# First norm and the projection to Q and K as one pipeline over chunks

## The chip, the cores and the metric

The kernel runs on one core of one Trainium2 chip. The metric is the device time of one execution in microseconds (us); the kernel before takes 4406.68 us, the median of three runs from 4405.6 to 4408.85. A program written in Bass gives each engine its own list of instructions (TensorE: PE, VectorE: DVE, ScalarE: ACT, GpSimd: POOL, SyncE: SP, which here issues DMAs), in the order of the code; engines wait for each other by semaphores alone.

## The reference

Four residual layers run over 4096 tokens of width 256. The change lies in the front of the first:

```
def _layernorm(x, axis=-1, eps=1e-05):
    m = jnp.mean(x, axis=axis, keepdims=True)
    v = jnp.var(x, axis=axis, keepdims=True)
    return (x - m) / jnp.sqrt(v + eps)
...
q = _rope(proj(Wq, bq), e)          # proj: x @ W.T + b, 16 heads of 16
k = _rope(proj(Wk, bk), e)
v = proj(Wv, bv)
att = jnp.where(causal, q @ k.T / 4, -inf);  y = softmax(att) @ v
x = x + y @ Wo.T + bo
```

Behind it come a mixture of 64 experts (8 per token), a state space layer (Mamba) and a mixture of 8 small experts, each with its norm ahead. As the reference applies it, the rotation multiplies value and bias by one factor per token and column, cos + sin; the kernel gets that factor as a table `rope`.

## The kernel before, in words

x lies transposed in SBUF: `x_t` is 128 partitions by 2 halves (KD) by 4096 tokens, so a mean over the width is a sum over partitions. Tokens go in 8 chunks (NCH) of 512 (CH).

`layernorm` (L83) is a stage of its own. SyncE loads x in eight slices (L119). TensorE takes means of all chunks with a 128x128 matrix of 1/256 (L136), VectorE subtracts (L163), ScalarE squares (L178). The variances of four chunks are collected as four rows of one PSUM bank (L143, weights 128x4), so that one Sqrt (L182) and one reciprocal (L167) do for four chunks; a matmul with 4 rows of weights (L151) spreads a chunk's row over 128 partitions, and VectorE multiplies (L171).

`project_qk` (L185) is the next stage, and starts when all of that is done. It first loads weights, biases and the rope table (L215 to L219). Per chunk c there are four steps j: Q and K, two halves each. A step is two f32 matmuls (L249), bias and rope (`value`, L264), the high bf16 part (`high`, L287), what is left (`less_high`, L270), its bf16 part (`middle`, L291), the third part on GpSimd (L239), and three DMAs that store six blocks of 128x512 bf16, parts repeated, to `qk_rows` in DRAM (L228). Buffers are one per step j; `high` of the next chunk waits until the stores of this chunk's step j have landed. All engines run a hardware loop over c.

`attention` (L310) follows. Before its first score it needs V of the first four tiles (L990, from the normed x that stays in SBUF), which waits for six constants (L1107) and V's weights; among the six is a memset of three rows of `k_rows` on VectorE (L749). GpSimd clears the rest of these rows (L627). SyncE issues in program order: two constants, V's weights, four loads for the tail (L590 to L593), then ten pairs of row loads (`load_rows`, L534 and L536).

Stages are separated by a barrier: `Stage.__exit__` clears the semaphores and lets all engines meet (L65, L66). The order within a stage is what is written; no scheduler moves anything.

## Time and profile before

| | us |
|---|---|
| median of 3 runs | 4406.68 |
| the profiled execution | 4412.75 |
| its span, first to last instruction | 4411.0 |
| TensorE busy | 3800.8 |
| VectorE busy | 2989.2 |
| ScalarE busy | 2359.5 |
| GpSimd busy | 2261.8 |

The profile is of one execution. The span begins with its first instruction; 1.75 us lie around it. The profile gives for every instruction its start, its length and its line in the code, and for every idle time which engine's instruction (or which DMA) ended it. [...] Ends of matmuls are modelled; starts are measured.

The stages, by their first instruction: norm 0.8 us, projection to Q and K 54.89 us, attention 146.99 us. The rest, from 170 us to the end, holds attention itself (to about 1950 us), the experts (to about 2870 us), the state space layer and the small experts.

### The profile page before, as it was taken

How to read it: one execution, taken by the hardware profiler on the slowest of the kernel's cores; microseconds unless marked ns; L12 is line 12 of the kernel's file. 1: busy time of each engine (PE TensorE's matmuls, PEld its weight loads, DVE VectorE, ACT ScalarE, POOL GpSimd, SP SyncE). 2: the span in 40 equal slices, each digit the busy share in tenths (PEclk: the TensorE clock that was granted, in tenths of full speed). 3: DMA queues.
4: the chain of work that ended last, by engine and by line, in shares of the span. 5: the costliest groups of instructions: out<-in, count | busy, mean ns of one | idle time of the engine just before them, and what ended most of it. 6: DMA issues, size and time to landing. Idle time of an engine off the chain costs nothing. (4 is left out here: it accounts for less than half of the span.)

```text
span 4411.0 us, 61379 instructions
## 1 busy us (share of the span) xinstructions
PE 3800.8 (86%) x19906; PEld 1928.2 (44%) x19906; DVE 2989.2 (68%) x3917; ACT 2359.5 (53%) x4824; POOL 2261.8 (51%) x2624
## 2 busy tenths in 40 slices
PE   8699999999999999953999999968677777776699
PEld 2333333333333333313988888833233333332266
DVE  5567788788878878823433333347498999999743
ACT  4477777777777777741443333336344444444243
POOL 2434553543322222216777777785576777776400
PEclk8899999999999999976999999979788999998899
DMA  5632232231121122114999999954111111111000
GB/s 184 187 96 74 67 89 57 70 79 47 48 73 52 40 70 57 42 36 138 340 329 327 323 327 323 294 227 167 64 36 38 43 43 43 43 42 42 24 30 24
DMA packets 239648, 511.40 MB, mean 116 GB/s; under 512 B 48525, under 2 KB 118051, under 8 KB 233100
## 3 DMA queue, kind: packets, MB, share of 16 engines
q1 hardware_dynamic: 195676, 422.92, 30.5%
q0 software_dynamic: 39056, 76.24, 5.7%
q10 hardware_dynamic: 4608, 8.39, 0.5%
q8 instruction: 161, 2.64, 0.3%
q14 instruction: 147, 1.20, 0.1%
HBM read 411.17 MB, written 104.60 MB: 117 GB/s over the span
## 5 line engine op out<-in xcount | busy, mean ns | idle before, releaser
L764 DVE TENSOR_REDUCE attn_part_max<-attn_score_q 128x2 f32<-128x1024 f32 (+1 forms) x1152 | 1298.2, 1162 | 307.0 <-PE attn_score_q L1007 204.0
L906 ACT ACTIVATE attn_prob<-attn_score 128x512 f32<-128x512 f32 (+3 forms) x2304 | 1158.6, 566 | 394.2 <-PE attn_score L1045 390.0
L1045 PE MATMUL attn_score<-attn_q_rows,attn_k_rows 99*128 99x512 bf16 (+3 forms) x2304 | 746.3, 365 | 4.1 <-ACT attn_prob L906 4.1
L1924 POOL TENSOR_TENSOR mb_gain<-mb_dtx,mb_b_row 128x2048 f32<-128x2048 f32 x128 | 579.1, 4525 | 285.6 <-DVE mb_h L1970 268.9
L1970 DVE TENSOR_TENSOR_SCAN mb_h<-mb_decay,mb_last,mb_gain 128x512 f32<-128x512 f32 x512 | 617.9, 1266 | 81.9 <-ACT mb_decay L1854 29.6
L1063 PE MATMUL attn_acc<-attn_prob,attn_v_all 128*32 128x512 f32 (+3 forms) x4608 | 623.6, 569 | 4.9 <-DVE attn_part_max L764 4.1
L1854 ACT ACTIVATE mb_decay<-mb_dt,mb_a_col 128x512 f32<-128x512 f32 x512 | 349.8, 686 | 422.4 <-DVE mb_h L1970 419.1
L1782 PE MATMUL mb_ps_y<-mb_ch,mb_ident 128*128 128x512 f32 x1024 | 555.0, 694 | 1.9 <-DVE mb_ch L1978 1.9
L1007 PE MATMUL attn_score_q<-attn_k_rows,attn_q_rows 96*128 96x512 bf16 x1792 | 534.8, 379 | 11.5 <-DVE attn_v_all L755 5.9
L1045 PEld LDWEIGHTS attn_score<-attn_q_rows,attn_k_rows 99*128 99x128 bf16 x2304 | 216.5, 97 | 648.7 <-ACT attn_prob L906 414.8
L1297 PE MATMUL exp_ps_h<-exp_x_k,exp_w_gu 128*128 128x128 f32 x3840 | 483.7, 276 | 0.0
L1297 PEld LDWEIGHTS exp_ps_h<-exp_x_k,exp_w_gu 128*128 128x128 f32 x3840 | 456.7, 193 | 0.1
L1261 DVE TENSOR_TENSOR exp_h_a<-exp_act_a,exp_ps_h 128x128 f32<-128x128 f32 x320 | 92.2, 288 | 452.3 <-ACT exp_act_b L1233 449.6
L659 POOL TENSOR_SCALAR_AFFINE_SELECT attn_prob<-attn_prob 128x128 f32<-128x128 f32 x512 | 131.2, 292 | 502.8 <-ACT attn_prob L906 502.4
L1208 POOL DMA_INDIRECT y_rows<-exp_y,exp_to_row x320 | 325.3, 1016 | 98.9 <-issue 73.1
L1202 POOL DMA_INDIRECT exp_rows<-x_rows,exp_from_row x320 | 309.4, 967 | 105.7 <-issue 85.8
L1782 PEld LDWEIGHTS mb_ps_y<-mb_ch,mb_ident 128*128 128x128 f32 x1024 | 231.6, 226 | 261.9 <-issue 254.7
L1978 DVE TENSOR_TENSOR mb_ch<-mb_h,mb_ps_c 128x2048 f32<-128x2048 f32 x128 | 292.8, 2287 | 11.4 <-issue 0.4
L1774 PE MATMUL mb_ps_c<-mb_c_part,mb_sel 96*128 96x512 bf16 x128 | 54.5, 426 | 282.4 <-DVE mb_ch L1978 280.6
L1232 ACT ACTIVATE exp_act_a<-exp_ps_h 128x128 f32<-128x128 f32 x320 | 88.7, 277 | 388.9 <-PE exp_ps_h L1297 383.0
L730 POOL DMA_INDIRECT slot_meta<-attn_meta,attn_slot x256 | 250.8, 980 | 67.6 <-issue 55.1
L1007 PEld LDWEIGHTS attn_score_q<-attn_k_rows,attn_q_rows 96*128 96x128 bf16 x1792 | 172.9, 98 | 165.0 <-DVE attn_part_max L764 12.1
(274 smaller groups left out, 4930.2 us busy)
## 6 DMA issues: line engine op xcount, KB each, us to landing
exp_w_gu<-in_gate_up SPq DMA_DIRECT2D x320, 512.0 KB
csin_got<-y_rows SPq DMA_DIRECT2D x32, 1024.0 KB
mb_b_row<-b_rows SPq DMA_DIRECT2D x128, 256.0 KB
exp_w_dn<-in_down SPq DMA_DIRECT2D x320, 64.0 KB
num_rows<-attn_acc_sb SPq DMA_DIRECT2D x128, 128.0 KB
attn_half<-num_rows SPq DMA_DIRECT2D x32, 512.0 KB, 6.1
qk_rows<-qkv_part SPq DMA_DIRECT2D x32, 384.0 KB
attn_q_rows<-qk_rows SPq DMA_DIRECT2D x128, 96.0 KB
```

The source lines that it names most:

```text
L764: dve.tensor_reduce(part_max[:, p % PART_RING, 2 * a:2 * a + 2, q:q + 1], score_q[:, item % 2, :, 0:width], AX_X, ALU.max).then_inc(max_ta ...
L906: act.activation(prob[:, s % 2, r, lo:CH], score[:, item % 3, lo:CH], ACT.Exp, scale=DH ** -0.5).then_inc(score_taken, 1)
L1007: mm = pe.matmul(out, lhs, k_rows[0:ROWS, k0:k0 + CH], start=True, stop=True)
L1045: pe.matmul(score[:, item % 3, lo:CH], k_rows[0:ROWS + 3, k0:k0 + P], q_rows[0:ROWS + 3, p % Q_RING, lo:CH], start=True, stop=True).then_i ...
L1063: mm = pe.matmul(acc[32 * r:32 * r + 32, lo:CH], v_all[:, 4 * q + r, c:c + 32], prob[:, s % 2, r, lo:CH], start=(q == 0 and j > 0), stop=( ...
L1202: pool.indirect_dma_start(out=rows[:, t % RING, :], out_offset=None, in_=xn_dram, in_offset=bass.IndirectOffsetOnAxis(from_row[:, t:t + 1], 0)
L1208: pool.indirect_dma_start(out=yt_dram, out_offset=bass.IndirectOffsetOnAxis(to_row[:, t:t + 1], 0), in_=y[:, t % RING, :], in_offset=None, ...
L1297: mm = pe.matmul(ps_h[:, u, m * P:(m + 1) * P], w_gu[:, v, at:at + P], x_k[:, u, k, :], start=(k == 0), stop=(k == KD - 1))
L1782: mm = pe.matmul(ps_y[:, m, :], ident[:], ch[:, g % 2, m, :], start=(n == 0), stop=(n == NS - 1))
L1854: act.activation(decay[:, i % 2, :], dt[:, c % 2, m, :], ACT.Exp, scale=a_col[:, m, n:n + 1]).then_inc(decay_ready, 1)
L1924: pool.tensor_tensor(gain[:, g % 2], dtx[:, c % 2], b_row[:, g % RING, :].unsqueeze(1).to_broadcast([P, KI, CH]), ALU.mult).then_inc(gain_ ...
L1970: dve.tensor_tensor_scan(h[:, m, :], decay[:, i % 2, :], gain[:, g % 2, m, :], last[:, n, m:m + 1], ALU.mult, ALU.add).then_inc(h_ready, 1)
```

## The change

One function, `norm_project_qk`, takes the place of `layernorm` and `project_qk`. It is one stage and one loop over chunks, written out: while chunk c is projected, the mean, the squares, the variance and 1 / std of chunk c + 1 are made between its steps. The variance comes from the same matrix of 1/256 as the mean, so that it stands on all 128 partitions at once; ScalarE makes 1 / std as exp(-0.5 * ln(var + eps)), out of PSUM and back into it. Mean and variance use one PSUM bank in turn, `moment`; each step of the projection has a bank of its own. SyncE loads x's first slice, then weights and biases, then x and rope slice by slice. The table of ScalarE's functions is loaded once ahead of all.

```diff
-def layernorm(nc, name, w, x_t, y_t, x_dram=None):
...
-def project_qk(nc, xn, w, qk_dram):
...
+def norm_project_qk(nc, w, x_t, xn, qk_dram):
+    steps = [(w_, m) for w_ in range(2) for m in range(KD)]
+    J = len(steps)
+    with Stage(nc, "qkv") as s:
         ones = s.sb("ones", [P, P])
         eps = s.sb("eps", [P, 1])
+        sq = s.sb("sq", [P, KD, CH])
...
+        val = s.sb("val", [P, J, CH])
+        rest = s.sb("rest", [P, J, CH])
+        part = s.sb("part", [P, J, 3, CH], BF16)
+        moment = s.ps("moment", [P, CH])
+        rstd = s.ps("rstd", [P, CH])
+        ps = s.ps("ps", [P, J, CH])
+        x_loaded = [s.sem(f"x_loaded{c}") for c in range(NCH)]
+        rope_loaded = [s.sem(f"rope_loaded{c}") for c in range(NCH)]
...
+        def cols(c):
+            return slice(c * CH, (c + 1) * CH)
         with s.block() as block:
             @block.sync
             def _(sp):
+                def load_x(c):
+                    sp.dma_start(x_t[:, :, cols(c)], w["x"][:, :, cols(c)]).then_inc(x_loaded[c], 16)
+                def load_rope(c):
+                    sp.dma_start(rope[:, cols(c)], w["rope"][:, cols(c)]).then_inc(rope_loaded[c], 16)
+                load_x(0)
+                for dst, name in ((w_qk[:, 0], "wq"), (b_qk[:, 0], "bq"), (w_qk[:, 1], "wk"), (b_qk[:, 1], "bk")):
+                    sp.dma_start(dst, w[name]).then_inc(loaded, 16)
+                load_rope(0)
+                for c in range(1, NCH):
+                    load_x(c)
+                    load_rope(c)
+                for c in range(NCH):
                     for j, (which, m) in enumerate(steps):
+                        sp.wait_ge(low_ready, c * J + j + 1)
                         for first, n, a in Q_RUNS:
                             src = (part[:, j, a:a + 1, :].to_broadcast([P, n, CH]) if which == 0 else part[:, j, 0:n, :])
+                            sp.dma_start(qk_dram[which, first:first + n, m * P:(m + 1) * P, cols(c)].rearrange("b p t -> p b t"),
+                                         src).then_inc(stored[j], 16)
+                for j in range(J):
+                    sp.wait_ge(stored[j], 48 * NCH)
             @block.gpsimd
             def _(pool):
+                pool.memset(ones[:], 1.0 / D).then_inc(const_ready, 1)
+                pool.memset(eps[:], EPS).then_inc(const_ready, 1)
+                for c in range(NCH):
+                    for j in range(J):
+                        pool.wait_ge(mid_ready, c * J + j + 1)
+                        pool.tensor_tensor(part[:, j, 2, :], rest[:, j, :], part[:, j, 1, :], ALU.subtract).then_inc(low_ready, 1)
             @block.tensor
             def _(pe):
+                def means(c):
+                    pe.wait_ge(x_loaded[c], 16)
+                    if c >= 1:
+                        pe.wait_ge(log_ready, c)
+                    for k in range(KD):
+                        mm = pe.matmul(moment[:], ones[:], x_t[:, k, cols(c)], start=(k == 0), stop=(k == KD - 1))
+                    mm.then_inc(mean_ready, 1)
+                def variance(c):
+                    pe.wait_ge(squared, c + 1)
+                    for k in range(KD):
+                        mm = pe.matmul(moment[:], ones[:], sq[:, k, :], start=(k == 0), stop=(k == KD - 1))
+                    mm.then_inc(var_ready, 1)
+                def project(c, j):
+                    which, m = steps[j]
+                    if j == 0:
+                        pe.wait_ge(normed, c + 1)
+                    if c >= 1:
+                        pe.wait_ge(val_ready, (c - 1) * J + j + 1)
+                    for k in range(KD):
+                        mm = pe.matmul(ps[:, j, :], w_qk[:, which, k, m * P:(m + 1) * P], xn[:, k, cols(c)], start=(k == 0),
+                                       stop=(k == KD - 1))
+                    mm.then_inc(ps_ready, 1)
+                pe.wait_ge(const_ready, 2)
+                means(0)
+                variance(0)
                 pe.wait_ge(loaded, 16 * 4)
+                for c in range(NCH):
+                    more = c + 1 < NCH
+                    project(c, 0)
+                    if more:
+                        means(c + 1)
+                    project(c, 1)
+                    project(c, 2)
+                    if more:
+                        variance(c + 1)
+                    project(c, 3)
             @block.vector
             def _(dve):
+                def center(c):
+                    dve.wait_ge(mean_ready, c + 1)
+                    for k in range(KD):
+                        ins = dve.tensor_tensor(xn[:, k, cols(c)], x_t[:, k, cols(c)], moment[:], ALU.subtract)
+                    ins.then_inc(centered, 1)
+                def normalise(c):
+                    dve.wait_ge(rstd_ready, c + 1)
+                    dve.wait_ge(squared, c + 1)
+                    dve.tensor_tensor(xn[:, :, cols(c)], xn[:, :, cols(c)], rstd[:].unsqueeze(1).to_broadcast([P, KD, CH]),
+                                      ALU.mult).then_inc(normed, 1)
                 def value(c, j):
                     which, m = steps[j]
+                    dve.wait_ge(ps_ready, c * J + j + 1)
+                    dve.wait_ge(rope_loaded[c], 16)
+                    if c >= 1:
+                        dve.wait_ge(high_ready, (c - 1) * J + j + 1)
+                        dve.wait_ge(rest_ready, (c - 1) * J + j + 1)
+                    dve.scalar_tensor_tensor(out=val[:, j, :], in0=ps[:, j, :], scalar=b_qk[:, which, m:m + 1], in1=rope[:, cols(c)],
+                                             op0=ALU.add, op1=ALU.mult).then_inc(val_ready, 1)
                 def less_high(c, j):
+                    dve.wait_ge(high_ready, c * J + j + 1)
+                    if c >= 1:
+                        dve.wait_ge(low_ready, (c - 1) * J + j + 1)
+                        dve.wait_ge(mid_ready, (c - 1) * J + j + 1)
                     dve.tensor_tensor(rest[:, j, :], val[:, j, :], part[:, j, 0, :], ALU.subtract).then_inc(rest_ready, 1)
+                center(0)
+                normalise(0)
+                dve.wait_ge(loaded, 16 * 4)
+                for c in range(NCH):
+                    more = c + 1 < NCH
+                    value(c, 0)
+                    if more:
+                        center(c + 1)
+                    value(c, 1)
+                    less_high(c, 0)
+                    value(c, 2)
+                    less_high(c, 1)
+                    if more:
+                        normalise(c + 1)
+                    value(c, 3)
+                    less_high(c, 2)
+                    less_high(c, 3)
             @block.scalar
             def _(act):
+                def square(c):
+                    act.wait_ge(centered, c + 1)
+                    if c >= 1:
+                        act.wait_ge(var_ready, c)
+                    act.activation(sq[:], xn[:, :, cols(c)], ACT.Square).then_inc(squared, 1)
+                def inverse_std(c):
+                    act.wait_ge(var_ready, c + 1)
+                    if c >= 1:
+                        act.wait_ge(normed, c)
+                    act.activation(rstd[:], moment[:], ACT.Ln, bias=eps[:]).then_inc(log_ready, 1)
+                    act.wait_ge(log_ready, c + 1)
+                    act.activation(rstd[:], rstd[:], ACT.Exp, scale=-0.5).then_inc(rstd_ready, 1)
                 def high(c, j):
+                    act.wait_ge(val_ready, c * J + j + 1)
+                    if c >= 1:
+                        act.wait_ge(stored[j], 48 * c)
                     act.activation(part[:, j, 0, :], val[:, j, :], ACT.Copy).then_inc(high_ready, 1)
                 def middle(c, j):
+                    act.wait_ge(rest_ready, c * J + j + 1)
                     act.activation(part[:, j, 1, :], rest[:, j, :], ACT.Copy).then_inc(mid_ready, 1)
+                act.preload_act_table_set("natural_log_exp_and_others")
+                act.wait_ge(const_ready, 2)
+                square(0)
+                inverse_std(0)
+                for c in range(NCH):
+                    more = c + 1 < NCH
+                    high(c, 0)
+                    if more:
+                        square(c + 1)
+                    high(c, 1)
+                    middle(c, 0)
+                    high(c, 2)
+                    middle(c, 1)
+                    if more:
+                        inverse_std(c + 1)
+                    high(c, 3)
+                    middle(c, 2)
+                    middle(c, 3)
```

In attention, V's weights and biases are asked for first, and the rows of the first two heads ahead of the loads for the tail:

```diff
@@ -583,15 +577,17 @@
                         sp.dma_start(xn_dram[j * CH:(j + 1) * CH, :].rearrange("(i p) d -> p i d", p=P), rows
                                      ).then_inc(rows_stored, 16)
+                sp.dma_start(w_v[:], w["wv"]).then_inc(wv_loaded, 16)
+                sp.dma_start(b_v[:], w["bv"]).then_inc(wv_loaded, 16)
                 sp.dma_start(ident[:], w["consts"][:, 0:P]).then_inc(const_loaded, 16)
                 sp.dma_start(mask, w["consts"][:, P:2 * P]).then_inc(const_loaded, 16)
-                sp.dma_start(w_v[:], w["wv"]).then_inc(wv_loaded, 16)
-                sp.dma_start(b_v[:], w["bv"]).then_inc(wv_loaded, 16)
+                for p in loads[-1][:2]:
+                    load_rows(p)
                 sp.dma_start(rc[:], w["route_consts"]).then_inc(tail_loaded, 16)
                 sp.dma_start(w_o[:], w["wo"]).then_inc(tail_loaded, 16)
                 sp.dma_start(b_o[:], w["bo"]).then_inc(tail_loaded, 16)
                 sp.dma_start(w_gate[:], w["gate0"]).then_inc(tail_loaded, 16)
-                for p in loads[-1]:
+                for p in loads[-1][2:]:
                     load_rows(p)
                 sp.wait_ge(filled, 3)
                 for n in range(10):
@@ -2372,8 +2368,7 @@
         z_dram = nc.dram_tensor("z_gate", [KI, P, T], F32).ap()
         with nc.sbuf_tensor("tile_row", [P, TILE_BLOCKS], I32) as tile_row:
             with nc.sbuf_tensor("xn1", [P, KD, T], F32) as xn:
-                layernorm(nc, "ln1", w, x_t, xn, x_dram=w["x"])
-                project_qk(nc, xn, w, qk_dram)
+                norm_project_qk(nc, w, x_t, xn, qk_dram)
                 attention(nc, w, xn, x_t, qk_dram, xn_dram, meta_dram, tile_expert, tile_row)
             experts(nc, w, xn_dram, meta_dram, tile_expert, tile_row, yt_dram)
         with nc.sbuf_tensor("xs_t", [P, KI, T], F32) as xs_t:
```

The order of TensorE's instructions at the start of the program. Before, all means, variances and spreads (`ln_`), then the loop of the projection (`qkv_ps`):

```order
L136 MATMUL ln_mean<-x_t,ln_ones 128x512 x16
L143 MATMUL ln_var<-ln_sq,ln_to_row 4x512 x16
L151 MATMUL ln_scale<-ln_rstd,ln_pick 128x512 x8
L113 UNCONDITIONAL_BRANCH
L242 UNCONDITIONAL_BRANCH
L245 UNCONDITIONAL_BRANCH
L245 ISA
L249 ISA
L249 MATMUL qkv_ps<-xn,qkv_w_qk 128x512
L249 ISA
L249 MATMUL qkv_ps<-xn,qkv_w_qk 128x512
```

After (line numbers in these pieces are those of the changed kernel):

```order
L168 MATMUL qkv_moment<-x_t,qkv_ones 128x512 x2
L174 MATMUL qkv_moment<-qkv_sq,qkv_ones 128x512 x2
L184 MATMUL qkv_ps<-xn,qkv_w_qk 128x512 x2
L168 MATMUL qkv_moment<-x_t,qkv_ones 128x512 x2
L184 MATMUL qkv_ps<-xn,qkv_w_qk 128x512 x4
L174 MATMUL qkv_moment<-qkv_sq,qkv_ones 128x512 x2
L184 MATMUL qkv_ps<-xn,qkv_w_qk 128x512 x4
L168 MATMUL qkv_moment<-x_t,qkv_ones 128x512 x2
```

Chunk 1's mean now stands behind chunk 0's first step, and its variance behind the third; x2 are the two matmuls of a group.

The order of ScalarE's instructions at the same place. Before, the loop of squares and the two Sqrt, then the copies of the projection (from `qkv_val` the high part, from `qkv_rest` the middle part):

```order
L176 ISA
L178 ISA
L178 ACT_TABLE_LOAD
L178 ACTIVATE ln_sq<-xn 128x2x512
L176 REGISTER_ALU
L176 COMPARE_AND_BRANCH
L182 ACT_TABLE_LOAD
L182 ACTIVATE ln_std<-ln_var,ln_eps 4x512 x2
L113 UNCONDITIONAL_BRANCH
L282 UNCONDITIONAL_BRANCH
L287 ACTIVATE qkv_part<-qkv_val 128x512 x2
L291 ACTIVATE qkv_part<-qkv_rest 128x512
```

After, with Ln (L264) and Exp (L266) between:

```order
L278 ACT_TABLE_LOAD
L258 ACTIVATE qkv_sq<-xn 128x1024
L264 ACTIVATE qkv_rstd<-qkv_moment,qkv_eps 128x512
L266 ACTIVATE qkv_rstd<-qkv_rstd 128x512
L272 ACTIVATE qkv_part<-qkv_val 128x512
L258 ACTIVATE qkv_sq<-xn 128x1024
L272 ACTIVATE qkv_part<-qkv_val 128x512
L276 ACTIVATE qkv_part<-qkv_rest 128x512
L272 ACTIVATE qkv_part<-qkv_val 128x512
L276 ACTIVATE qkv_part<-qkv_rest 128x512
L264 ACTIVATE qkv_rstd<-qkv_moment,qkv_eps 128x512
L266 ACTIVATE qkv_rstd<-qkv_rstd 128x512
```

The square of the next chunk stands behind the first high part, Ln and Exp behind the second middle part and ahead of the fourth high part.

The order of VectorE's instructions. Before, from the reciprocals of the norm on, past the barrier to the first steps of the projection:

```order
L167 RECIPROCAL ln_rstd<-ln_std 4x512 x2
L171 TENSOR_TENSOR xn<-xn,ln_scale 128x2x512 x8
L113 UNCONDITIONAL_BRANCH
L253 UNCONDITIONAL_BRANCH
L264 SCALAR_TENSOR_TENSOR qkv_val<-qkv_ps,qkv_b_qk,qkv_rope 128x512 x2
L270 TENSOR_TENSOR qkv_rest<-qkv_val,qkv_part 128x512
L264 SCALAR_TENSOR_TENSOR qkv_val<-qkv_ps,qkv_b_qk,qkv_rope 128x512
L270 TENSOR_TENSOR qkv_rest<-qkv_val,qkv_part 128x512
L264 SCALAR_TENSOR_TENSOR qkv_val<-qkv_ps,qkv_b_qk,qkv_rope 128x512
```

After, from the start:

```order
L208 TENSOR_TENSOR xn<-x_t,qkv_moment 128x512 x2
L214 TENSOR_TENSOR xn<-xn,qkv_rstd 128x2x512
L224 SCALAR_TENSOR_TENSOR qkv_val<-qkv_ps,qkv_b_qk,qkv_rope 128x512
L208 TENSOR_TENSOR xn<-x_t,qkv_moment 128x512 x2
L224 SCALAR_TENSOR_TENSOR qkv_val<-qkv_ps,qkv_b_qk,qkv_rope 128x512
L232 TENSOR_TENSOR qkv_rest<-qkv_val,qkv_part 128x512
L224 SCALAR_TENSOR_TENSOR qkv_val<-qkv_ps,qkv_b_qk,qkv_rope 128x512
L232 TENSOR_TENSOR qkv_rest<-qkv_val,qkv_part 128x512
L214 TENSOR_TENSOR xn<-xn,qkv_rstd 128x2x512
L224 SCALAR_TENSOR_TENSOR qkv_val<-qkv_ps,qkv_b_qk,qkv_rope 128x512
L232 TENSOR_TENSOR qkv_rest<-qkv_val,qkv_part 128x512 x2
```

Centering of the next chunk (L208) now stands between the first two values (L224), and its product with 1 / std (L214) behind the second rest (L232).

## Rows read from the trace of the kernel before

**Rows 1.** Windows: stretch, length; busy PE, PEld, DVE, ACT, POOL; clock; DMA share; GB/s.
```profile
40.00:55.00 15.00, 10.64 (x12) 3.10 (x12) 10.49 (x9) 0.00 (x0) 0.00 (x0) 0.50 0.00 0
...
75.00:140.00 65.00, 48.69 (x100) 16.75 (x98) 36.13 (x53) 31.65 (x55) 33.18 (x29) 0.96 1.03 340
```

**Rows 2.** Timeline of SyncE's queue: start, length in us, line, instruction, count.
```profile
0.81 6.11 SPq L119 DMA_DIRECT2D x_t<-in_x  x8
...
54.89 0.36 SPq L215 DMA_DIRECT2D qkv_w_qk<-in_wq  x1
...
69.35 73.97 SPq L228 DMA_DIRECT2D qk_rows<-qkv_part  x96
...
142.50 0.83 SPq L228 DMA_DIRECT2D qk_rows<-qkv_part  x1
...
146.99 0.37 SPq L586 DMA_DIRECT2D attn_ident<-in_consts  x1
```

**Rows 3.** Waits of ScalarE and SyncE, 60 to 146 us: total, times, longest.
```profile
ACT qkv_part L287 <- DMA qk_rows<-qkv_part: 33.7, 28, 2.0
...
SPq L231 <- DMA qk_rows<-qkv_part: 2.1, 1, 2.1
```

**Rows 4.** Timeline of TensorE, matmuls and weight loads.
```profile
5.87 17.18 PE L136 MATMUL ln_mean<-x_t,ln_ones 128*128 128x512 f32 x32 [5.87 <-DMA x_t<-in_x]
...
14.09 0.30 PEld L136 LDWEIGHTS ln_mean<-x_t,ln_ones 128*128 128x128 f32 x2 [0.61 <-DVE xn L163]
...
60.31 5.13 PE L249 MATMUL qkv_ps<-xn,qkv_w_qk 128*128 x8 [7.48 <-DMA qkv_b_qk<-in_bk]
...
65.88 12.29 PE L249 MATMUL qkv_ps<-xn,qkv_w_qk 128*128 x28 [0.44 <-DVE qkv_val L264]
```

**Rows 5.** Windows where TensorE starts again behind its weights.
```profile
62.00:63.00 1.00, 1.00 (x2) 0.33 (x1) 0.00 (x0) 0.00 (x0) 0.00 (x0) 0.50 1.07 459
...
63.00:64.00 1.00, 1.00 (x4) 0.49 (x3) 0.00 (x0) 0.00 (x0) 0.00 (x0) 0.89 0.44 180
```

**Rows 6.** Timeline of VectorE.
```profile
9.78 1.29 DVE L163 TENSOR_TENSOR xn<-x_t,ln_mean 128x512 f32 x2 [9.78 <-PE ln_mean L136]
...
14.47 1.28 DVE L163 TENSOR_TENSOR xn<-x_t,ln_mean 128x512 f32 x2 [0.43 <-PE ln_mean L136]
...
44.26 1.22 DVE L171 TENSOR_TENSOR xn<-xn,ln_scale 128x1024 f32<-128x1024 f32 x1 [1.10 <-PE ln_scale L151]
...
69.61 0.75 DVE L264 SCALAR_TENSOR_TENSOR qkv_val<-qkv_ps,qkv_b_qk,qkv_rope 128x512 f32<-128x512 f32 x1
...
70.28 0.68 DVE L270 TENSOR_TENSOR qkv_rest<-qkv_val,qkv_part 128x512 f32<-128x512 f32 x1
...
72.11 1.53 DVE L270 TENSOR_TENSOR qkv_rest<-qkv_val,qkv_part 128x512 f32<-128x512 f32 x1
```

**Rows 7.** Timeline of ScalarE, the last row from a later stage.
```profile
12.48 1.06 ACT L178 ACTIVATE ln_sq<-xn  x1
...
70.40 0.63 ACT L287 ACTIVATE qkv_part<-qkv_val 128x512 bf16<-128x512 f32 x1
...
2968.96 0.66 ACT L1493 ACTIVATE csin_moment<-csin_moment,csin_eps 128x512 f32<-128x512 f32 x1
```

**Rows 8.** Timeline of GpSimd.
```profile
70.40 2.70 POOL L239 TENSOR_TENSOR qkv_part<-qkv_rest,qkv_part 128x512 bf16<-128x512 f32 x2 [1.29 <-ACT qkv_part L291]
...
121.36 1.15 POOL L239 TENSOR_TENSOR qkv_part<-qkv_rest,qkv_part 128x512 bf16<-128x512 f32 x1 [1.13 <-ACT qkv_part L291]
```

**Rows 9.** Later stage with a mean and variance alike: TensorE's timeline, then a window.
```profile
2971.58 1.98 PE L1452 MATMUL csin_ps_z<-csin_xn,csin_w_in 128*128 128x512 f32 x4 [1.81 <-ACT csin_zb L1520]
...
3013.00:3016.00 3.00, 1.99 (x4) 0.68 (x4) 2.97 (x2) 1.49 (x4) 2.92 (x3) 1.00 0.24 89
```

**Rows 10.** Timeline at the head of attention, VectorE and TensorE.
```profile
147.92 3.47 DVE L749 MEMSET attn_k_rows<- 3x4096 bf16 x1 [10.21 <-PEq L66]
...
151.45 5.65 PE L990 MATMUL attn_score_q<-attn_w_v,xn 128*128 128x256 f32 x16 [20.19 <-DVE attn_k_rows L749]
```

## What I predict

> **What bounds the kernel now.** I read the page for the span (4411.0 us of an execution of 4412.75 us), then the windows over the first 150 us, then the timeline of each engine there, and last the waits. The change touches only the first norm, the projection to Q and K, and eight DMA issues at the head of attention; nothing later differs in what it does or in which order. So the question is by how much attention's first instruction, at 146.99 us [rows 2], comes earlier, and whether its own head gets shorter.
>
> Those 146.99 us have two halves. Until the weights are asked for at 54.89 the norm runs alone, and no store leaves. From 69.35 on the 96 stores of Q and K leave for 73.97 us [rows 2]: 0.77 us each, 2.31 us per step of three. The windows show that this half is held by the transfers: 340 GB/s and a DMA share of 1.03 from 75 to 140 us, TensorE busy in 48.69 of 65 us [rows 1]. The waits say the same: ScalarE's copy at L287 stood 33.7 us for earlier stores to free its buffer [rows 3]. A step stores six blocks of 128x512 bf16, 786 kB, and 786 kB at 340 GB/s are 2.3 us.
>
> The change can therefore take away most of the 54.9 us in front, but not the 74 us of stores, and it may find another bound before it gets there. It does: TensorE.
>
> **The new cycle.** One chunk now takes six groups of two f32 matmuls (four for Q and K, one mean, one variance). A group shows as four records, and 28 records took 12.29 us at the full clock [rows 4]: 0.44 each, 1.76 per group, 10.5 us per chunk. That is over the 9.25 us that a chunk's four steps of stores need, so the stores get slack and TensorE with its feedback sets the pace. A group's result is in use 2.15 us after its start: weights at 14.09 [rows 4], the subtraction at 16.24, which is the next after the one that began at 14.47 [rows 6]; thus 0.39 us behind the group's issue time.
>
> I lay the orders of the engines (they are in the pieces of order above) against each other, with t = 0 where the first group of chunk c starts. Durations: subtraction of the mean 1.29 for both halves, product with 1 / std 1.22, bias and rope 0.75, rest 0.69 [rows 6]; square 1.06, copy 0.63 [rows 7]; low part 1.15 [rows 8]. For Ln and Exp of 128x512 out of and into PSUM the nearest row is a Sqrt of that very shape, 0.66 [rows 7]; I take it for both.
> - TensorE: Q's first group 0 to 1.76, mean of c+1 to 3.52, two more groups to 7.04, variance 7.04 to 8.80 (its squares are ready at 6.4), last group to 10.56.
> - VectorE: value 0 at 2.15, mean subtracted 3.91 to 5.20, value 1 at 5.67, rest 0 at 6.35 to 7.0, value 2 at 7.43 to 8.18, then rest 1.
> - ScalarE: square 5.3 to 6.36, copy 6.45, middle 0 at 7.1 to 7.7, copy 8.22, middle 1 when rest 1 is there, then Ln and Exp.
> - GpSimd: low 0 from 7.75 to 8.9, just when rest 1 wants to start. In the trace a rest that met GpSimd's low part took 1.53 us: it began at 72.11, GpSimd's two ran from 70.40 to 73.10, and it ended at 73.64, 0.54 us behind them [rows 6, 8]. So rest 1 ends at 9.45 instead of 8.8.
> - From there the chain is in series: middle 1 to 10.1, Ln to 10.75, Exp to 11.45, product 11.5 to 12.75, and the next chunk's first group starts at **12.8**.
>
> So TensorE stands about 2.2 us in every 12.8, waiting for 1 / std. Bounds of the cycle: 10.5 (no idle time at all) and about 15 (rest 0 blocked as well, low parts drawn out, each delay handed on); 12.1 without the collision. I take 12.8, since the row with the collision is of these very instructions.
>
> **The head.** The first mean starts as before at 5.87, since the first slice of x is again the first DMA [rows 2, 4]. Its records run at the low rate: VectorE gets the result at 9.78, 3.91 us later [rows 6]. Then 1.29, and the square at once, 11.18 to 12.24 (before, it began at 12.48 [rows 7], since a table load stood ahead of it; now that is done beforehand), the variance at the same low rate, as TensorE stood for 3 us (3.9, to 16.2), Ln and Exp 1.4, product 1.22: first group of Q at **19.0**. That group is slow too: after 60.31 the granted clock was 0.50 until it rose in the window from 63 [rows 4, 5]. It costs 1.7 us in cycle 0. Weights, biases and rope are behind the first slice in the queue; a wait as at 60.31 is hidden under these 13 us.
>
> **The sum.** 19.0, cycle 0 with 14.5, six more with 76.8: chunk 7 starts at 110.3. It has four groups alone: P2's result at 116.0, value, copy, then behind value 3 rest and middle, low 2 done at 121.0 (10.7). The six stores behind it are issued by 125.6 (six by 0.77, with step 3's low part ready in time). From the end of the last issue, 143.33, to the next stage, 146.99, went 3.66 us before, 2.1 of them the landing [rows 2, 3]. 125.6 and 3.7 are **129.3**. That is 17.7 us earlier than 146.99.
>
> The bare saving in the front (54.9 and the 14.5 to the first store, 69.4 us) is far larger; the first store of the new pipeline leaves at about 29.6 (value 0 at 22.9, its rest behind the next chunk's centering at 27.0, middle and low part), so the stores take 96 us instead of 74. That is where the gain goes.
>
> **Other edits.** The two preset loops become written-out instructions, and DMA addresses constants: hidden behind waits on every engine, 0, at worst some tenths a chunk if code comes late. The two-row reciprocals of 3.34 us and the small matmuls to spread 1 / std go; they lay in the front that is gone. The double broadcast of 1 / std through 1/D ones is free: the variance group costs the same with 128 columns of weights. Semaphore clearing and one stage end less: in the 3.7 us and in the front already.
>
> **V's weights first: nothing.** TensorE's first V matmul at 151.45 was let go by VectorE's memset of attn_k_rows, which ran from 147.92 to 151.39 [rows 10]. The weights were asked for 0.9 us after the stage's start [rows 2] and were there. With them 0.9 us sooner the memset still ends last. The moved row loads (four issues ahead of the constants) bring the last of those about 3 us later, under GpSimd's memset, which runs on for 8 us. Bounds: 0.9 us gained, 1 us lost if ScalarE's copy of the mask is late; value 0.
>
> Against this execution, 4412.75 - 17.7 = 4395.0. The profiled execution lay 6.07 us above the median of the runs, 4406.68, all in parts that the change leaves alone, so the forecast for the median is **4389.0 us**.
>
> **Rivals.**
> - The clock falls (slower than before). TensorE now stands once in every cycle, 2.2 us. In the old front it was at 0.50 from 40 to 55 us though busy for 10.64 of 15 us [rows 1]. If each record took 0.85 us as at the start, six groups are 20.5 us and the cycle 22.7: seven cycles cost 69 us more, 4458. It decides from a cycle of 16.6 on, where more than 26.5 us are lost and the time is 8.8 us above before; that is a low clock in some 40% of the time. Against it: the later stage that projects to x and z stood 1.81 us for a result, and a stretch there with TensorE busy for 1.99 of 3 us was granted 1.00 [rows 9]. The old front's matmuls at 0.50 were of 4 rows of weights, which the change drops. I give it 7%. The Trainium skill speaks for this rival: "TensorE: Matmul & The Clock Gate", section "A second HAM failure mode: psum-queue depth-cycling", says that short idle times between groups that hand PSUM banks round let the clock swing. By that rule the time would be the rival's; the row of 1.00 disagrees with it at a like idle time.
> - The pipeline hands its delays on (no change to slightly faster). All of ScalarE's and VectorE's work is in one order, and Ln stands behind a middle copy that stands behind a rest. If every rest meets a low part, the cycle is 15: 7 x 2.2 = 15.4 us more, 4404. For it: four low parts are 4.6 us of each 12.8. Against: by the orders above only rest 1 meets one. 14%.
> - TensorE is never left waiting (much faster). If the chain behind the variance fits under the last group, 10.5 us a cycle: 7 x 2.3 = 16 us less, 4373. Against: behind the variance's result at 9.2 stand 0.66, 0.66 and 1.22 us, and the last group covers 1.8. 8%.
> - The change doesn't reach its aim, since loads of later slices of x and of rope delay the first stores. 6.8 MB of loads at 340 GB/s end at some 23 us, the first store comes at 29.6. 1%, some 4395.
>
> **How the numbers follow.** My own case, a cycle of 11.6 to 14 us, has 70%: 4381 to 4398. The rest as above. Within 0.2% means 8.8 us, what a measurement of this kernel can tell. Faster: 70 and 8, and some of the second rival: 82%. Same 10%, slower 8%. The range of 4376 to 4402 leaves out the two ends.
>
> **What would show it.** Right: the attention stage starts near 129 us; ACTIVATE Ln once per 12.8 us; TensorE's longest idle time there ends on the product with 1 / std, some 2.2 us each; granted clock 1.00 from 25 us on; DMA share between 0.7 and 0.8 where it was 1.03; SyncE waits for GpSimd's low part, ScalarE hardly for stores; a rest of about 1.4 us once a cycle; the V matmul again let go by the memset, 4.5 us after the stage starts. Wrong: a granted clock of 0.50 in the cycles, a share of 1.03 (then the stores still bound), or a cycle off by more than 1 us.

## The result, and the profile after

| | before | changed | forecast |
|---|---|---|---|
| median time | 4406.84 us (4405.6 to 4408.85, 4 runs) | 4372.36 us (4365.28 to 4377.68, 4 runs) | 4389.0 (4376 to 4402) |
| profiled execution: time, span | 4412.75, 4411.0 | 4373.4, 4371.4 | |
| mean granted clock | 0.940 | 0.946 | |
| attention's first instruction | 146.99 [rows 2] | 124.63 | 129.3 |
| one chunk's cycle | (stores: 9.25) | 12.39 | 12.8 |

The changed kernel is faster: ratio 0.992, 95% interval 0.9903 to 0.9938. It gained 34.5 us where 17.7 were forecast, and its median lies below the range. The direction and the mechanism in the front were right. About 5 of the missing 17 us are in the front. The rest is of two kinds: these four executions of the kernel before were some 6 us slower than its mean over 80 later ones, and the stages behind the front took less time, where the forecast had put no change. Against those 80 the gain is 28.7 us (ten executions of the changed kernel, mean 4372.5; the 80 have 4401.2).

The cycle first. TensorE's timeline after (start, length in us, engine, line, operation, tiles, count, idle time before and its releaser; four records, x4, are one group of two matmuls):

```profile
5.31 3.75 PE L168 MATMUL qkv_moment<-x_t,qkv_ones 128*128 128x512 f32 x4 [5.31 <-DMA x_t<-in_x]
11.59 2.40 PE L174 MATMUL qkv_moment<-qkv_sq,qkv_ones 128*128 128x512 f32 x4 [2.53 <-ACT qkv_sq L258]
16.70 3.52 PE L184 MATMUL qkv_ps<-xn,qkv_w_qk 128*128 128x512 f32 x4 [2.71 <-DVE xn L214]
...
30.62 1.98 PE L184 MATMUL qkv_ps<-xn,qkv_w_qk 128*128 128x512 f32 x4 [1.82 <-DVE xn L214]
32.45 1.88 PE L168 MATMUL qkv_moment<-x_t,qkv_ones 128*128 128x512 f32 x4
34.16 3.60 PE L184 MATMUL qkv_ps<-xn,qkv_w_qk 128*128 128x512 f32 x8
37.59 1.88 PE L174 MATMUL qkv_moment<-qkv_sq,qkv_ones 128*128 128x512 f32 x4
39.31 1.88 PE L184 MATMUL qkv_ps<-xn,qkv_w_qk 128*128 128x512 f32 x4
43.01 1.98 PE L184 MATMUL qkv_ps<-xn,qkv_w_qk 128*128 128x512 f32 x4 [1.81 <-DVE xn L214]
```

From 30.62 on each chunk reads alike: six groups back to back, then 1.82 us without work, ended by VectorE's product with 1 / std (L214). The starts 30.62 and 43.01 are 12.39 us apart. The first variance took 2.40 us, not the 3.9 assumed for the low rate: the granted clock was 1.00 from 9.6 to 13.0 us, then 0.50 until 19.9. The first Q group, at 16.70, took 3.52: that one was slow, as forecast.

Why TensorE stands, on VectorE, ScalarE and GpSimd (same columns):

```profile
24.36 0.68 DVE L232 TENSOR_TENSOR qkv_rest<-qkv_val,qkv_part 128x512 f32<-128x512 f32 x1
25.41 0.75 DVE L224 SCALAR_TENSOR_TENSOR qkv_val<-qkv_ps,qkv_b_qk,qkv_rope 128x512 f32<-128x512 f32 x1 [0.37 <-PE qkv_ps L184]
26.07 1.41 DVE L232 TENSOR_TENSOR qkv_rest<-qkv_val,qkv_part 128x512 f32<-128x512 f32 x1
29.35 1.22 DVE L214 TENSOR_TENSOR xn<-xn,qkv_rstd 128x1024 f32<-128x1024 f32 x1 [1.86 <-ACT qkv_rstd L266]
```

```profile
27.52 0.63 ACT L276 ACTIVATE qkv_part<-qkv_rest 128x512 bf16<-128x512 f32 x1 [0.70 <-DVE qkv_rest L232]
28.06 0.64 ACT L264 ACTIVATE qkv_rstd<-qkv_moment,qkv_eps 128x512 f32<-128x512 f32 x1
28.73 0.58 ACT L266 ACTIVATE qkv_rstd<-qkv_rstd 128x512 f32<-128x512 f32 x1
```

```profile
25.79 1.16 POOL L159 TENSOR_TENSOR qkv_part<-qkv_rest,qkv_part 128x512 bf16<-128x512 f32 x1 [24.74 <-ACT qkv_part L276]
```

The rest at 24.36 took 0.68 us. The one at 26.07 met GpSimd's low part, which ran from 25.79 to 26.95, and took 1.41, ending 0.53 us behind it; [rows 6, 8] had 1.53 and 0.54. Behind it the chain is in series: middle at 27.52, Ln at 28.06, Exp at 28.73, product at 29.35, matmul at 30.62.

Windows after (stretch, length; busy PE, PEld, DVE, ACT, POOL; granted clock; DMA share; GB/s), beside [rows 1]:

```profile
25.00:75.00 50.00, 42.72 (x98) 18.10 (x97) 34.63 (x46) 29.12 (x46) 18.33 (x16) 1.00 0.74 242
75.00:110.00 35.00, 29.54 (x68) 12.49 (x67) 24.55 (x31) 19.99 (x32) 13.74 (x12) 1.00 0.76 249
110.00:120.00 10.00, 2.08 (x5) 0.57 (x3) 4.06 (x6) 3.62 (x7) 4.91 (x4) 0.77 1.03 339
```

The granted clock stays at 1.00 through the cycles although TensorE stops in each of them. The DMA share is 0.74 where it was 1.03; only the last six stores fill the queue. The end of the front and attention's head, on SyncE's queue, ScalarE, VectorE and TensorE:

```profile
84.11 37.04 SPq L147 DMA_DIRECT2D qk_rows<-qkv_part  x41
124.63 0.35 SPq L580 DMA_DIRECT2D attn_w_v<-in_wv  x1
```

```profile
112.03 0.63 ACT L272 ACTIVATE qkv_part<-qkv_val 128x512 bf16<-128x512 f32 x1 [1.33 <-DMA qk_rows<-qkv_part]
...
128.93 0.29 ACT L955 ACTIVATE attn_mask_q<-attn_inv_bc 128x128 bf16<-128x128 f32 x1
```

```profile
125.55 3.47 DVE L745 MEMSET attn_k_rows<- 3x4096 bf16 x1 [9.85 <-PEq L66]
```

```profile
129.28 2.07 PE L986 MATMUL attn_score_q<-attn_w_v,xn 128*128 128x256 f32 x4 [17.20 <-ACT attn_mask_q L955]
```

The stores end at 121.15. From there to attention, 3.48 us; 3.66 before. The V matmul starts 4.65 us after the stage, 4.46 before [rows 2, 10], now let go by the mask's copy, 0.2 us behind the memset.

### The profile page after: what moved, and what is told of

The parts are those of the page before. It is cut to its first block and busy times, and to the rows that moved or that the text cites. A ratio compares the mean times of both kernels' runs of the same rounds, so it can differ in the third digit from the quotient of the medians.

```text
span 4371.4 us, 60776 instructions
## 1 busy us (share of the span) xinstructions
PE 3765.6 (86%) x19883; PEld 1918.9 (44%) x19890; DVE 2986.2 (68%) x3915; ACT 2359.8 (54%) x4830; POOL 2261.0 (52%) x2624
## 3 DMA queue, kind: packets, MB, share of 16 engines
q1 hardware_dynamic: 196532, 422.90, 30.7%
q14 instruction: 150, 1.22, 0.1%
## 5 line engine op out<-in xcount | busy, mean ns | idle before, releaser
L1778 PE MATMUL mb_ps_y<-mb_ch,mb_ident 128*128 128x512 f32 x1024 | 546.0, 684 | 1.9 <-DVE mb_ch L1974 1.9
L1003 PEld LDWEIGHTS attn_score_q<-attn_k_rows,attn_q_rows 96*128 96x128 bf16 x1792 | 172.8, 98 | 164.4 <-DVE attn_part_max L760 12.1
```

Of the source, the lines that this page charges most:

```text
L1003: mm = pe.matmul(out, lhs, k_rows[0:ROWS, k0:k0 + CH], start=True, stop=True)
L1778: mm = pe.matmul(ps_y[:, m, :], ident[:], ch[:, g % 2, m, :], start=(n == 0), stop=(n == NS - 1))
```

## Experiments in the front

In this section and the next, the base of each experiment is a set of runs of the kernel before, made beside it on the same chip. There are four such sets on four chips, 80 executions in all. All diffs are against the changed kernel unless another is named, and show the main lines.

**The store traffic, in both kernels** (`few_before`, `few_after`). One 128 kB store a step instead of 768 kB. The waits count 16 in place of 48, and attention reads that one block six times, so these two leave out five of the six stored blocks and serve for the timing of the front alone. The diff is that of `few_after`:

```
-                        for first, n, a in Q_RUNS:
+                        for first, n, a in Q_RUNS[2:]:
-                    sp.wait_ge(stored[j], 48 * NCH)
+                    sp.wait_ge(stored[j], 16 * NCH)
```

> The kernel before with the same cut in its stores. My theory: transfers bound its projection, 2.31 us a step; without them a step is TensorE's group and the wait for the next bank or VectorE's and ScalarE's pair, 1.8 to 2.0 us, and attention starts 10 to 16 us sooner. Rival (something else set the pace): still 2.3 us a step and at most 2 us sooner.

> The changed kernel with one store of 128 kB in place of three of 768 kB per step; attention reads that one block six times. My theory: transfers do not bind the new loop, so the cycle stays at 12.39 us and attention starts at most 4 to 6 us sooner, by the last chunk, whose steps come faster than their stores, and by the last landing. Rival (transfers still set the pace): a cycle near 10.5.

The old projection with few stores (TensorE's timeline, then a window):

```profile
58.33 58.02 PE L249 MATMUL qkv_ps<-xn,qkv_w_qk 128*128 x128 [7.15 <-DMA qkv_b_qk<-in_bk]
```

```profile
60.00:115.00 55.00, 55.00 (x125) 24.10 (x124) 44.73 (x60) 34.61 (x59) 39.93 (x28) 0.96 0.22 78
```

TensorE ran without a gap, 1.81 us a step instead of 2.31, and attention started at 124.49, 22.5 us sooner. Of these, 1.65 us are of the norm ahead, which the edit doesn't touch (the projection began at 53.24, not 54.89), and 1.15 of the last landing and the stage's end. The stores took 53.63 us from the first to the last instead of 73.97, 20.3 us less. That is more than the 10 to 16 us expected. So the transfers did hold the old projection. In the new front, fewer stores leave the cycle as it is (TensorE):

```profile
31.64 1.99 PE L184 MATMUL qkv_ps<-xn,qkv_w_qk 128*128 128x512 f32 x4 [1.82 <-DVE xn L214]
...
44.02 1.98 PE L184 MATMUL qkv_ps<-xn,qkv_w_qk 128*128 128x512 f32 x4 [1.82 <-DVE xn L214]
```

12.38 us with a sixth of the traffic. Attention started at 121.5, 3.1 us sooner than with all stores although its head was 1.0 us later. With the cycles alike, these 4.1 us come behind the last group of matmuls, from the queued stores and the last landing.

**GpSimd's part in the cycle** (`no_low`). The low part is left out (it stays zero, and all stores and waits remain):

```
-                        pool.tensor_tensor(part[:, j, 2, :], rest[:, j, :], part[:, j, 1, :], ALU.subtract).then_inc(low_ready, 1)
+                        pool.nop().then_inc(low_ready, 1)
```

> Leaves out GpSimd's third bf16 part (it stays zero); all stores and waits remain. My theory: the collision of the second rest with the first low part is on the loop through 1 / std, so the second rest takes 0.68 us instead of 1.41 and the cycle is 11.7 instead of 12.39; attention starts 5 to 7 us sooner. Rival (middle and Ln are held by something else): the rest is short and the cycle stays at 12.4.

```profile
31.05 1.98 PE L187 MATMUL qkv_ps<-xn,qkv_w_qk 128*128 128x512 f32 x4 [1.09 <-DVE xn L217]
...
42.70 1.98 PE L187 MATMUL qkv_ps<-xn,qkv_w_qk 128*128 128x512 f32 x4 [1.09 <-DVE xn L217]
```

The second rest took 0.68 like the others, the cycle fell to 11.65 and the idle time to 1.09: the collision costs 0.73 us a cycle. Attention started at 119.5. The forecast's number without the collision was 12.1, as much above the measured one as 12.8 was above 12.39. One run, 4364.73 us.

**What else is in the chain** (`ln_first`). Ln and Exp ahead of the copy of middle 1:

```
-                    middle(c, 1)
                     if more:
                         inverse_std(c + 1)
+                    middle(c, 1)
```

> The changed kernel with ScalarE's Ln and Exp issued ahead of the copy of middle 1 in the loop, so that 1 / std no longer stands behind the rest that meets GpSimd's low part; where the mean is formed is left as it is. If the chain from that rest to the product is what holds TensorE (idle 1.82 us in each 12.39), the variance's result alone lets Ln go and the cycle falls to 10.8 to 11.3 us, attention starting near 115 to 118. If the variance's own place in TensorE's order holds it (its result comes at 9.2 us of the cycle, then 0.64, 0.58 and 1.22), the cycle stays at 11.5 or more. Time some 5 to 9 us below the changed kernel's in the first case, 0 to 5 in the second.

```profile
31.56 1.98 PE L184 MATMUL qkv_ps<-xn,qkv_w_qk 128*128 128x512 f32 x4 [0.90 <-DVE xn L214]
...
43.03 1.98 PE L184 MATMUL qkv_ps<-xn,qkv_w_qk 128*128 128x512 f32 x4 [0.90 <-DVE xn L214]
```

The cycle is 11.47, idle 0.90: between the two expectations, at the second one's edge. Half of the idle time was the queue behind the rest. The other half is put down to the variance's own place: its result, 0.64, 0.58 and 1.22 us don't fit under the one group behind it. The next experiment moves it. Attention started at 120.1. Mean 4365.4 us (6 runs), 4366.82 median, ratio 0.9918 (0.9903 to 0.9934).

**The variance earlier** (`mean_ahead`). The mean of chunk c+2 is formed at the end of chunk c, so that the variance of c+1 can stand behind the second group, and Ln and Exp stand ahead of both middle copies (the orders of VectorE and ScalarE follow):

```
+                means(1)
...
                     more = c + 1 < NCH
-                    if more:
-                        means(c + 1)
                     project(c, 1)
-                    project(c, 2)
                     if more:
                         variance(c + 1)
+                    project(c, 2)
                     project(c, 3)
+                    if c + 2 < NCH:
+                        means(c + 2)
```

> A version that may beat both: the mean of chunk c + 2 stands at the end of chunk c, where TensorE waited 1.8 us for 1 / std, the variance of c + 1 behind the second group, Ln and Exp ahead of the middle parts, centering and the product with 1 / std earlier on VectorE. If TensorE's idle time is all that separates a cycle of 12.39 us from its own 10.5, the cycle becomes 10.5 to 10.7 and attention starts at 111 to 114 us; the median falls 12 to 13 us below the changed kernel's 4372. Rival (the stores bind again as soon as the cycle nears 9.25 us): a cycle above 11, ScalarE waiting for stores in many chunks. The later stages' clock adds some 5 us either way.

TensorE, then a window:

```profile
31.85 1.98 PE L174 MATMUL qkv_moment<-qkv_sq,qkv_ones 128*128 128x512 f32 x4 [0.41 <-ACT qkv_sq L258]
...
42.82 1.98 PE L174 MATMUL qkv_moment<-qkv_sq,qkv_ones 128*128 128x512 f32 x4 [0.41 <-ACT qkv_sq L258]
```

```profile
30.00:100.00 70.00, 66.56 (x152) 28.00 (x150) 53.54 (x71) 44.27 (x70) 33.53 (x26) 1.00 0.88 290
```

The cycle is 10.97 us, above the 10.5 to 10.7 expected: TensorE is idle 0.41 in it, now waiting for the squares, and ScalarE waited for stores ten times, 9.1 us in all, so something of the rival is there too. The DMA share is 0.88. Attention started at 113.8, within the range expected and 10.8 us sooner than in the changed kernel. Median 4364.16 us (4358.19 to 4374.43, 6 runs), ratio 0.9915 (0.989 to 0.994). That is the lowest median of the kernels here that leave nothing out, 8 us below the changed kernel's where 12 to 13 were expected. Its time can't be told from that of the one before, though attention starts 6.3 us sooner. In the profiled executions this lead was used up within attention, whose instructions are the same: the experts start at 2013.1 us in `ln_first` and at 2012.9 in `mean_ahead`. Attention took 1893.0 us in the one and 1899.1 in the other, with TensorE busy for 1742.5 and 1748.2 of them. Why isn't known.

## Experiments behind the front

**The two parts of the change, one alone each.** `norm_only` is the changed kernel with attention's DMA issues in the old order; `vorder_only` is the kernel before with the new one:

```
-                sp.dma_start(ident[:], w["consts"][:, 0:P]).then_inc(const_loaded, 16)
-                sp.dma_start(mask, w["consts"][:, P:2 * P]).then_inc(const_loaded, 16)
                 sp.dma_start(w_v[:], w["wv"]).then_inc(wv_loaded, 16)
                 sp.dma_start(b_v[:], w["bv"]).then_inc(wv_loaded, 16)
+                sp.dma_start(ident[:], w["consts"][:, 0:P]).then_inc(const_loaded, 16)
+                sp.dma_start(mask, w["consts"][:, P:2 * P]).then_inc(const_loaded, 16)
+                for p in loads[-1][:2]:
+                    load_rows(p)
```

> The one pipeline alone, attention's DMA order as before. My theory: V's weights first are worth nothing, since the first V matmul waits for constants: this is within 2 us of the changed kernel, and the matmul starts 4.5 us after the stage (4.65 in the changed kernel, let go by the copy of the mask, which now is loaded later). Rival (the later gain comes from attention's head being fed sooner): 4380 or more.

> The kernel before with the new order of attention's DMA issues alone (V's weights and bias ahead of the constants, two row loads behind them). Theory A (the order is worth nothing, as the first V matmul waits for the memset of attn_k_rows or for the copy of the mask, not for the weights): first V matmul 4.4 to 4.7 us after the stage's start as before, and no difference in time. Theory B (it is what brings the gain that the front doesn't explain): 5 to 10 us faster, with the later stages shorter.

`norm_only`: 4366.77 us median (6 runs), ratio 0.9928 (0.9912 to 0.9943). `vorder_only`: 4403.15 (12 runs), ratio 1.0004 (0.9993 to 1.0015). The first V matmul starts 4.5 us after the stage in both. No gain from the order of V's weights shows in either kernel. In the kernel before it is within some 5 us of nothing; on top of the new front the mean is 4.1 us lower without it (against `after_again`, six runs each), which is outside the 2 us expected, but no more than the scatter allows. The rival, 4380 or more, didn't come.

**The changed kernel again, and both with a later start.** Memsets of VectorE hold back the first load (12 in `after_late` and 9 in `after_level`, 2 in `before_late`), or stand between the last store's landing and the end of the stage (9, `after_gap`). The diff is that of `after_level`; SyncE waits for the last of them:

```
+                for n in range(9):
+                    dve.memset(rest[:], 0.0).then_inc(delay, 1)
+                    dve.wait_ge(delay, n + 1)
```

> The changed kernel once more, unchanged, for more samples of the part of the gain that the front does not explain. Its front starts attention 22.4 us sooner than before; the profiled execution was 39 us shorter. Theory A (the remaining 17 us are how TensorE's clock happened to fall in later stages whose instructions are the same): the executions spread over some 10 us, and their median is between 4370 and 4386. Theory B (the gain of the later stages belongs to the change): the median is again within 3 us of 4372 and the spread is as small as that of the kernel before.

> The changed kernel with twelve memsets of VectorE ahead of the first load, each waited for, so that everything starts about 22 us later and attention starts at the time at which it started before. Theory A (clock in later stages by chance): about 4372 + 22 = 4394, give or take 6. Theory B2 (the later stages depend on the absolute time at which they start): back at the time of before, 4407, within 2. Theory B (the changed instructions or the places of their buffers shorten later stages): 4394 within 2, with the lead in the later stages kept in full.

> The kernel before with two memsets of VectorE ahead of the first load, so that everything starts some 3.6 us later, nothing else changed. Theory A (clock by chance in every execution): 4407 + 3.6 = 4410, with a spread of the executions like that of before, 3 us, or wider; stages later than the front differ from before by some us either way. Theory B2 (time of start decides): a stage or two differ by 4 us and more in all executions alike, so that the median is off 4410 by more than 3. Theory B: 4410 within 1.5.

> The changed kernel, whose first load waits for nine memsets of VectorE. Each took 2.26 us with its gap in the run with twelve, so the loads start some 20.3 us later; with the 2.3 us that the head then took longer (variance at the low rate) attention should start at 147, where the kernel before starts it. Theory A (the lead of the front is all that the change does; what else separates the runs is the clock of the later stages, which scatters by itself): the same time as the kernel before of this call, within some 4 us. Theory B (something that the new front leaves behind, in placement or in the phase of the clock, makes the later stages shorter by itself): 5 to 10 us faster than the kernel before, at the same start of attention.

> The changed kernel with nine memsets of VectorE, 20.3 us in all, between the landing of the last store and the end of the stage, so that attention starts near 146 us after a front that ran unhindered. Theory A (what the new front leaves behind isn't a matter of when its work runs): the time is that of the run with the loads held back, 4389.2 us on the mean, some 8 to 11 below the kernel before though attention starts with it. Theory B (the phase in which TensorE's clock is when attention begins decides, and standing 20 us resets it): the time is that of the kernel before, 4397 to 4401.

The first three decide little by themselves. The median of `after_again`, 4372.46, fits both of its theories, its spread of 13.7 us only the first. In `after_late` the twelve memsets held the first load back by 27.1 us, not 22, and attention started at 154.4. The numbers expected for it and for `before_late` were counted from 4407 for the kernel before, whose median in that set was 4399.34. So the table below takes every kernel's time and start against those of the kernel before.

**The form of the code alone.** The kernel before with its seven preset loops written out, as `for c in range(0, NCH):` in place of `with pe.Fori(0, NCH) as c:` and so on:

> The kernel before with its seven preset loops of the first norm and of the projection as written-out instructions, nothing else changed (the one part of the change that alters the code of every engine and not what it computes). In three kernels with the old front the time less the start of attention is 4253.2, 4254.4 and 4254.8 us (means); in five with the new front 4242.9 to 4247. Theory A (some 8 us of the gain lie behind the front because the code of the old front is written as loops, through where the later code stands): attention starts at 147 as before, and the time falls by 6 to 10 us. Theory B (it is the new front's work that leaves the later stages quicker): attention starts at 147 and the time is that of the kernel before, within some 3 us.

All of them in one table. "Time" is the mean, less the mean of the kernel before in the same set. "Start" is that of attention in the one profiled execution of each kernel, less 147.0, the start in the kernel before. The last column is the first less the second: what came about behind the front.

| kernel | runs | median, ratio (interval) | time | start | behind the front |
|---|---|---|---|---|---|
| `before_late` | 12 | 4406.09, 1.0015 (1.0003 to 1.0027) | +6.7 | +4.8 | +1.9 |
| `vorder_only` | 12 | 4403.15, 1.0004 (0.9993 to 1.0015) | +1.2 | -0.4 | +1.6 |
| `written_out` | 12 | 4394.84, 0.9986 (0.9974 to 0.9999) | -6.3 | -1.8 | -4.5 |
| `after_again` | 6 | 4372.46, 0.9941 (0.9924 to 0.9958) | -26.6 | -20.1 | -6.5 |
| `norm_only` | 6 | 4366.77, 0.9928 (0.9912 to 0.9943) | -30.7 | -21.2 | -9.5 |
| `after_late` | 12 | 4402.63, 1.0003 (0.9991 to 1.0015) | +1.3 | +7.4 | -6.1 |
| `after_level` | 12 | 4387.77, 0.9971 (0.9961 to 0.9982) | -11.0 | -1.0 | -10.0 |
| `after_gap` | 12 | 4389.53, 0.9975 (0.9962 to 0.9988) | -12.3 | -2.2 | -10.1 |
| `ln_first` | 6 | 4366.82, 0.9918 (0.9903 to 0.9934) | -34.8 | -26.9 | -7.9 |
| `mean_ahead` | 6 | 4364.16, 0.9915 (0.989 to 0.994) | -37.2 | -33.2 | -4.0 |

The executions of one kernel have a standard deviation of 4 to 7 us (6.9 over the 80), and attention's start moved by 2.3 us from one profiled execution to another (124.63 and 126.9 for the same kernel, as the first variance took 2.40 us in one and 3.78 in the other, and the groups behind it were slow for longer). So one line is good for some 4 or 5 us, not more. Together they say this. Seven rows with the new front lie 4 to 10 us lower behind it, mean 7.7; two with the old one lie 1.6 and 1.9 higher. With attention's start level with the kernel before, the changed kernel is still faster, 4387.77 us, ratio 0.9971 (0.9961 to 0.9982). My theory for that run, that the lead of the front is all, fell. The other side of that expectation, 5 to 10 us faster at the same start, is what came, and its upper end at that. Where the delay stood made no difference (`after_gap` against `after_level`), nor did 7.4 us of extra delay (`after_late`, ratio 1.0003) take it away.

`written_out` settles little. Its time fell by 6.3 us, the near edge of what theory A expected, but attention also started 1.8 us sooner, and 4.5 us are left behind the front, ratio of the whole 0.9986 (0.9974 to 0.9999). With an uncertainty of 4 to 5 us on such a row, the form of the loops may be nearly none of the cause, a part, or most of it. What carries the rest isn't settled.

**Where it shows.** It goes with TensorE's clock. The 80 executions of the kernel before in these sets run from 4389.29 to 4418.39 us, and their time goes with the mean granted clock: 4412.2 us at 0.940 (5 executions), 4403.5 at 0.943 (14), 4396.6 at 0.945 (15), 4391.3 at 0.947 (8). That is 3 us for each 0.001, within one kernel, though executions of one clock value still differ by 4 to 13 us.

In time it shows most in the Mamba stage (the state space layer) and the last experts, whose instructions are the same in all kernels; attention moves too, from 1891.6 to 1899.1 us in the fifteen profiled executions, and the experts behind it from 848.8 to 857.3. In the Mamba stage, from the first matmul that spreads its input C over the partitions to the first load of the next stage, the profiled executions took 1057.2 us (before), 1053.4 (`vorder_only`), 1043.4 (`before_late`), 1040.9 (`written_out`), 1048.4 (changed), 1040.8 (`after_again`), 1044.7 (`after_level`). The two ends of this stretch, before and then in `after_again` (TensorE, then SyncE's queue):

```profile
3132.82 0.38 PE L1774 MATMUL mb_ps_c<-mb_c_part,mb_sel 96*128 96x512 bf16 x1
...
4189.97 0.33 SPq L2092 DMA_DIRECT2D small_ident<-in_ident  x1
```

```profile
3110.55 0.38 PE L1770 MATMUL mb_ps_c<-mb_c_part,mb_sel 96*128 96x512 bf16 x1
...
4151.25 0.33 SPq L2088 DMA_DIRECT2D small_ident<-in_ident  x1
```

The windows of its first 300 us, before and then changed:

```profile
3133.00:3433.00 300.00, 213.90 (x418) 89.22 (x418) 258.25 (x188) 125.30 (x217) 210.22 (x81) 0.82 0.12 38
```

```profile
3106.00:3406.00 300.00, 212.03 (x425) 87.97 (x424) 260.82 (x190) 127.07 (x221) 213.44 (x82) 0.85 0.13 39
```

At 0.85 against 0.82 the same 300 us hold more of the same work. In the last stage, before (window, then TensorE):

```profile
4202.00:4205.00 3.00, 3.00 (x5) 1.45 (x6) 1.47 (x15) 1.44 (x7) 0.00 (x0) 0.50 0.00 0
```

```profile
4202.05 3.76 PE L2114 MATMUL small_ps_v<-small_w_v,small_ones 128*128 128x512 f32 x4
```

and the same place after:

```profile
4164.00:4167.00 3.00, 3.00 (x15) 1.94 (x15) 2.71 (x23) 0.66 (x4) 0.00 (x0) 1.00 0.00 0
```

```profile
4164.90 1.96 PE L2110 MATMUL small_ps_v<-small_w_v,small_ones 128*128 128x512 f32 x4
```

One group, 3.76 us at 0.50 and 1.96 at 1.00. In the kernel before, this stage's first output matmul starts 26.2 us after the stage; in the changed one, 22.0. `vorder_only` had 26.1, `before_late` 20.8, `written_out` 21.9. So the old front can have the quick pattern too. Of four profiled executions with the old loops, three had the slow Mamba stage (1053 us or more); of eleven others none had. These are single executions, one of each kernel.

## Why the prediction was right, and where it was wrong

**What bounds the kernel: right.** The projection hung on the transfers (22.5 us gone with few stores, 20.3 of them from the first store to the last). The new front hangs on TensorE and its feedback (nothing gone from the cycle with few stores).

**The cycle: right, 0.4 us high.** 12.8 forecast, 12.39 measured. The collision of rest 1 with GpSimd's low part was there once a cycle with the price read from [rows 6, 8]. Low part 0 began 1.43 us behind rest 0's start where the orders laid side by side gave 1.4, and Ln and Exp took 0.64 and 0.58 where 0.66 each was taken from the Sqrt. Half of the 0.4 us was there when rest 1 ended, 9.25 us into the cycle instead of 9.45; the other half is ScalarE's three operations behind it, 1.86 us from that end to the product instead of 2.05. The granted clock stayed at 1.00.

**The head: 2.3 us too late.** First Q group at 16.70, not 19.0. The mean came 0.7 us sooner, with its load and a group of 3.75 us, and the variance ran in 2.40 us, as the granted clock was still 1.00 when it began. In `after_again` it took 3.78 and attention started 2.3 us later; with the same order ahead it took 1.98 us in `after_gap` and 2.94 in `ln_first`. A rate that can fall either way should have been a term with a range of some 2 us.

**The front's end.** 124.63 against 129.3. The 4.7 us are these 2.3, the cycles (13.92 for the first, not 14.5, and 0.41 off each of six, 3.0 together), less 0.7 that the last stores came later than counted: ScalarE stood 1.33 and 1.16 us for buffers. The gain in the front was 22.4 us, not 17.7. The two reciprocals of 3.34 us that fell away with the old front were of four rows each, not of two.

**V's weights: right as far as the runs can tell.** The weights never held the first V matmul: it starts 4.5 to 4.7 us after the stage with either order. In the changed kernel the mask's copy let it go, not the memset, 0.2 us behind it; that case stood in the forecast as a bound.

**The rivals.** The lower clock (4458) and the handed-on delays (4404) did not come. The Trainium skill, page "TensorE: Matmul & The Clock Gate", section "A second HAM failure mode: psum-queue depth-cycling", tells of a bf16 kernel whose clock swings with short idle times between groups, which speaks for the first; here 1.82 us idle in each 12.39 left the granted clock at 1.00, so the trace disagrees with it. "TensorE never waits" did not come either; `mean_ahead` gets nearest, with 0.41 us idle a cycle.

**The step that failed** is the last of the sum: "all in parts that the change leaves alone, so the forecast for the median is 4389.0 us". It took two things as fixed that aren't.
- The base. Three runs of the kernel before lay within 3.3 us, at 4406.68. Eighty have a mean of 4401.2 and reach from 4389 to 4418. 5.5 us of the forecast's error are this, whether by chance or by the chip of those first runs; the four later sets have means of 4399.5 to 4403.4.
- The later stages. That their instructions are the same was read as that their time is the same. Behind the new front they took about 8 us less. Before, they begin at 2042.6 us (experts), 2892.6 and 3101.2 (the state space layer's input projection and the layer itself) and 4190.0 (small experts).

With the measured front and these, 4401.2 - 22.4 - 7.7 is 4371.1, against 4372.36 measured. The range was built from the bounds of the front alone, 4381 to 4398 and the rivals beside it. A term of some 10 us either way for stages whose clock is below 1.00, which the profile before shows (0.82 in the window above), would have held the result. That these three terms make up the error, within the 1 or 2 us by which such means are uncertain, is shown by the runs; what makes the later clock fall less often behind the new front is open. Of the explanations tried, the order of V's loads, the start of attention and the place of a delay are out. The written-out loops carry 4.5 us, give or take as much. The place of the buffers was not tried.

## What to carry to other kernels

Lay the engines' in-order queues side by side with durations from the trace: this gave a cycle within 4%, and shows which operation to move. Here Ln ahead of one copy was worth 0.9 us a cycle, and with the variance one group earlier 1.4. When a phase held by transfers is merged with one that stores nothing, look first for the new bound, here the chain behind the last reduction of each chunk. And where TensorE's granted clock is below 1.00 in long stages behind the change, don't carry a gain in the front to the end as it stands: measure the kernel before many times first, and hold the starts level with a delay to see what is left.

## What the hardware showed that I had not expected

- One kernel's time goes with its mean granted clock, 3 us for 0.001 over 80 executions, a spread of 29 us in 4401. Four runs lay within 3.3 us of each other and 6 from the mean of the 80.
- The same instructions took 1040.8 to 1057.2 us in the Mamba stage, at a mean granted clock of 0.90 over the stage in one kernel's profiled execution (`written_out`) and 0.87 in another's (before).
- A VectorE subtraction with both inputs in SBUF that started beside GpSimd's subtraction lasted until 0.53 us behind the latter's end, at 1.41 us instead of 0.68, in every cycle.
- TensorE's granted clock stayed at 1.00 with 1.82 us of idle time in each 12.39 us.
